# A decoder layer with top-2 experts: seven accumulator banks and two copying engines in the expert stage, and another order in the front steps

## The chip, the cores and the metric

The kernel runs on one core of one Trainium2 chip. The metric is device time in microseconds. Engines in the text: TensorE (PE), VectorE (DVE), ScalarE (ACT), GpSimd (POOL), and SP, which issues DMAs. The sequence of each engine is written out by hand; engines wait for one another with semaphores, each in its own program order.

## The reference, cut to what matters

x and ctx are 64 x 64 tokens of width 128. The first attention sums over earlier blocks of 64 tokens, and a sequence has only one, so it reduces to its bias, which the kernel adds; then come cross attention over each sequence of 64 and a mixture of 32 experts of which each token uses two.

```python
x = x + _L0_attn_ref(_layernorm(x), ...)
x = x + _L0_xattn_ref(_layernorm(x), ctx_1024, ctx_1024, Wq, bq, Wk, bk, Wv, bv)
x = x + _L0_ffn_ref(_layernorm(x), router_w, expert_weights)
# _L0_ffn_ref:
logits = jnp.einsum('bsh,eh->bse', x, router_w)
rw = jax.nn.softmax(logits, axis=-1).reshape(T, E)
vals, idx = jax.lax.top_k(rw, TOP_K)                       # TOP_K = 2, E = 32, T = 4096
w_masked = jnp.zeros_like(rw).at[jnp.arange(T)[:, None], idx].set(vals)
out_flat, _ = jax.lax.scan(lambda acc, we: (acc + x_flat * we[0][:, None] @ we[1], None), ...)
```

## The kernel before, in words

**Front steps.** The 4096 tokens are 32 tiles of 128, in 8 quads of 4 tiles. steps() runs i = 0 to 9 as a pipeline of three stages: in step i quad p = i has keys, values and scores computed, quad b = i - 1 its softmax, its product with v, the sum x2 and the router's logits, and quad d = i - 2 its two experts per token (max, max_index, hot, osum), the rank of each token within its expert (rk_ps, pick, ridx) and its normalised rows xn. GpSimd then scatters the rows of the quad to xrows in HBM, 8 scatters per quad (4 tiles x 2 experts), 64 in all. On TensorE a step is: keys into pCK, key bias into pS, transposes of prob into pPT, products with v into pO and pN, scores into pS, ranks into pR, value bias and v's tile products into pV, x2's transposes into pN, the logits into pR.

**Expert stage.** The tokens form two groups of 16 tiles (quads 0 to 3 and 4 to 7). For each group there are 64 chunks of 128 rows: the first 128 rows of each of the 32 experts, and 32 further ones that a table names (rows and expert). Four chunks are a piece, 256 KB: 16 pieces per group, 32 in all, even ones of first chunks (one load), odd ones of further chunks (four loads of 64 KB whose rows come from the table, and on TensorE experts read from it). A piece is loaded to one of eight buffers xc by SP, transposed by TensorE (turn_chunks) into pXQ or pCK, copied to xcT[0] or xcT[1] by DVE (chunks_T), multiplied by W_all (products) into pV or pPT, copied to yc by ACT and sent to yrows by a DMA that ACT issues (put). The transposes of a piece stand one ahead of the products of the piece before. ring_turn is four pieces, TURNS = 4 ring turns are a group. Turns 0 and 1 of group 0 are woven into steps 8 and 9 (r of steps()), turns 2 and 3 follow, and group 1 is a hardware loop of two passes of two turns (last_group). SP starts group g when all of its scatters have landed (scat[g]) and waits for the table (tab_done) before the further chunks.

**Around it.** On DVE counts, chunk_ends, chunk_tables and table_to_sbuf make the table of a group; row_shifts, row_shift_sums and chunk_places make yidx, the places in yrows from which each token's two results are gathered; gates and gate_sums make the gates. GpSimd waits for yidx and for all y transfers of group g, then issues the 32 gathers of the group; DVE adds the gated rows to xres and SP writes the output. These are the last instructions of GpSimd: its order is 64 scatters, then 64 gathers.

## Time and profile before

| | |
|---|---|
| runs shown | 220.66, 221.77, 228.58 us; median 221.77 |
| profiled execution | 220.63 us, its span 218.9 us |
| PE, DVE, ACT, POOL busy, share of the span | 57%, 58%, 36%, 58% |
| granted TensorE clock, mean | 0.841 |
| granted clock at 110 to 115, 115 to 120, 130 to 135, 135 to 140, 140 to 160 us | 0.67, 0.99, 0.50, 0.60, 1.00 |
| mean DMA share and rate, 134 to 165.5 us | 0.95, 268 GB/s |
| mean DMA share and rate, 78 to 105 us | 0.76, 227 GB/s |

The span runs from the first to the last instruction; the rest of the execution's time lies around it. Steps 0 to 7 of the front take up to 85 us, steps 8 and 9 with the first eight pieces up to 107 us, the other eight pieces of group 0 up to 126 us, group 1 up to 166 us, and from 166 us TensorE and ACT have nothing to do. A timeline row is: start, duration, engine, line, operation, output <- inputs, count, and in brackets how long the engine was idle before it and what ended that. A granted clock of 1.00 is 2.4 GHz and one of 0.50 is 1.2 GHz.

### The profile page before, as it was taken

Reading aid. Unit: us, or ns where it says so; the run is one execution under the profiler, and the core shown is the slowest. Engines: PE = TensorE matmul, PEld = TensorE weight load, DVE = VectorE, ACT = ScalarE, POOL = GpSimd, SP = SyncE. Lnnn points to the kernel's source line nnn. Section 1 sums busy time; section 2 is a strip of 40 time slices with the busy share of each in tenths; the row PEclk is TensorE's granted clock in tenths of the full one; section 3 lists DMA queues with packets and bytes.
Section 4 is the critical chain, followed back from the end, with each engine's and each line's share of the span. In section 5 each row is a group of like instructions: output and inputs, shape, how many; then the busy total and the mean of one; then the engine's idle time right before and its main releaser. Section 6 shows DMA issues by size and latency. Waiting matters only on the chain.

```text
span 218.9 us, 3869 instructions
## 1 busy us (share of the span) xinstructions
PE 123.9 (57%) x1067; PEld 99.7 (46%) x1068; DVE 127.3 (58%) x569; ACT 78.3 (36%) x183; POOL 126.6 (58%) x146
## 2 busy tenths in 40 slices
PE   0898787878788776969858913988940000000000
PEld 0556465656656555957757803977840000000000
DVE  0857797887969966846793785333587222222320
ACT  2446686676849384643312311342430000000000
POOL 5000008777777777777573007777777777777740
PEclk9999999999999999997979975799996555555555
DMA  6699999931111146899836895999988334241411
GB/s 181 166 324 264 325 413 375 335 128 58 48 48 64 50 139 186 252 287 269 252 113 183 235 272 160 263 292 346 262 223 229 85 70 96 52 104 48 108 36 48
DMA packets 58114, 40.42 MB, mean 185 GB/s; under 512 B 4304, under 2 KB 53744, under 8 KB 58096
## 3 DMA queue, kind: packets, MB, share of 16 engines
q1 hardware_dynamic: 36768, 23.08, 35.3%
q10 hardware_dynamic: 17232, 8.74, 13.7%
q0 software_dynamic: 4096, 8.40, 13.3%
q8 instruction: 8, 0.13, 0.3%
q14 instruction: 10, 0.08, 0.2%
HBM read 21.32 MB, written 18.87 MB: 184 GB/s over the span
## 4 chain that ended last, share of the span: by engine, by line
PE 42%; DVE 16%; POOL 15%; issue 10%; ACT 9%; DMA 4%; ACTq 1%; POOLq 1%; DVEq 0%
POOL yg L432 15%; PE pPT L874 7%; PE pV L874 7%; PE pV L966 4%; PE pR L979 3%; PE pXQ L836 3%; PE pV L962 3%; PE pO L923 3%; PE pCK L836 2%; DVE xcT L672 2%; PE pPT L836 2%; PE pS L931 2%; DMA pack_a<-in_pack_a 2%; ACT probT L490 2%; ACT xnT L517 2%
## 5 line engine op out<-in xcount | busy, mean ns | idle before, releaser
L421 POOL DMA_INDIRECT xrows<-xn,ridx x64 | 63.2, 988 | 50.7 <-DVE ridx L775 32.1
L432 POOL DMA_INDIRECT yg<-yrows,yidx x64 | 60.6, 947 | 32.7 <-issue 18.9
L815 DVE SCALAR_TENSOR_TENSOR xres<-yg,gate,xres 128x128 f32<-128x128 f32 x64 | 18.0, 346 | 35.4 <-DMA yg<-yrows,yidx 35.1
L874 PE MATMUL pV<-W_all,xcT 128*128 128x128 f32 (+1 forms) x128 | 19.9, 306 | 10.7 <-DVE xcT L672 10.7
L874 PEld LDWEIGHTS pV<-W_all,xcT 128*128 128x128 f32 x128 | 18.0, 217 | 11.7 <-issue 8.9
L874 PE MATMUL pPT<-W_all,xcT 128*128 x128 | 19.2, 296 | 4.6 <-DVE xcT L672 2.3
L874 PEld LDWEIGHTS pPT<-W_all,xcT 128*128 128x128 f32 x128 | 16.7, 204 | 7.2 <-issue 7.2
L470 ACT ACTIVATE yc<-pV 128x512 f32<-128x512 f32 x16 | 9.6, 597 | 25.3 <-PE pV L874 23.6
L672 DVE COPY xcT<-pXQ 128x512 f32<-128x512 f32 x16 | 11.0, 688 | 11.7 <-PE pXQ L836 11.4
L672 DVE COPY xcT<-pCK 128x512 f32<-128x512 f32 x16 | 11.0, 685 | 8.4 <-PE pCK L836 7.5
L470 ACT ACTIVATE yc<-pPT 128x512 f32<-128x512 f32 x16 | 9.5, 594 | 17.2 <-PE pPT L874 17.2
L640 DVE BATCH_NORM_STATS2 stats<-xres 128x6 f32<-128x128 f32 x64 | 13.9, 280 | 0.3
L496 ACT ACTIVATE xn<-xres,nmr,rstd 128x128 f32<-128x128 f32 x32 | 13.1, 483 | 0.9 <-ACT yc L470 0.5
L979 PE MATMUL pR<-prep,xnT 128*128 128x32 f32 x64 | 8.6, 279 | 6.9 <-ACT xnT L517 6.9
L979 PEld LDWEIGHTS pR<-prep,xnT 128*128 128x128 f32 x64 | 7.7, 191 | 8.8 <-ACT xnT L517 8.8
L836 PE MATMUL pXQ<-ident,xc 128*128 128x128 f32 x64 | 11.1, 302 | 0.0
L900 PE MATMUL pCK<-ctxT,prep 128*128 128x512 f32 x16 | 10.2, 727 | 0.4 <-ACT prep L461 0.4
L966 PEld LDWEIGHTS pV<-pack_b,ctxT 128*128 128x128 f32 x64 | 8.6, 208 | 3.8 <-issue 3.8
L966 PE MATMUL pV<-pack_b,ctxT 128*128 128x128 f32 x64 | 10.2, 307 | 0.0
L836 PE MATMUL pCK<-ident,xc 128*128 128x128 f32 x64 | 10.1, 283 | 0.1
L923 PE MATMUL pO<-v,probT 128*128 128x129 f32 x48 | 7.4, 291 | 4.8 <-ACT probT L490 4.8
L693 DVE MAX8 top<-logit 128x8 f32<-128x32 f32 x32 | 3.8, 180 | 10.3 <-ACT logit L522 10.3
(136 smaller groups left out, 237.9 us busy)
## 6 DMA issues: line engine op xcount, KB each, us to landing
yrows<-yc ACTq DMA_DIRECT2D x32, 256.0 KB, 3.5
xrows<-zeros SPq DMA_DIRECT2D x2, 2048.0 KB, 13.6
xc<-xrows SPq DMA_DIRECT2D x16, 256.0 KB, 3.9
xc<-xrows SPq DMA_DIRECT2D x64, 64.0 KB
out<-xres SPq DMA_DIRECT2D x8, 256.0 KB, 2.3
xrows<-xn,ridx POOLq DMA_INDIRECT x64
yg<-yrows,yidx POOLq DMA_INDIRECT x64, 2.5
ctxT<-in_ctx_T SPq DMA_DIRECT2D x3, 256.0 KB, 4.1
```

The source lines that it names most:

```text
L421: pool.indirect_dma_start(xrows[q // GQ], bass.IndirectOffsetOnAxis(ap=ridx[:, t, k:k + 1], axis=0), xn[:, t, :], None).then_inc(scat[q // ...
L432: pool.indirect_dma_start(yg[:, t, k, :], None, yrows[g], bass.IndirectOffsetOnAxis(ap=yidx[:, t, k:k + 1], axis=0)).then_inc(yg_in[q][k], 16)
L470: act.activation(yc[s][:, :, :], pY[s % 2][:, :].rearrange("p (c d) -> p c d", c=LC), ACT.Copy).then_inc(yc_done, 1)
L496: last = act.activation(xn[:, t, :], xres[:, t, :], ACT.Identity, bias=nmr[:, j:j + 1], scale=rstd[:, 1, i * TQ + j:i * TQ + j + 1])
L640: last = dve.bn_stats(stats[:, w, j, :], xres[:, q * TQ + j, :])
L672: dve.tensor_copy(xcT[s % 2][:, :], pT[s % 2][:, :]).then_inc(xcT_done, 1)
L815: last = dve.scalar_tensor_tensor(xres[:, t, :], yg[:, t, k, :], gate[:, t, k:k + 1], xres[:, t, :], ALU.mult, ALU.add)
L836: last = pe.transpose(dst[:, j * P:(j + 1) * P], src[:, j, :], ident[:, :])
L874: last = pe.matmul(pY[s % 2][:, j * D:(j + 1) * D], xcT[s % 2][:, j * P:(j + 1) * P], W_all[:, ds(cols[j], D)], start=True, stop=True)
L923: last = pe.matmul(pv_t[j], probT[:, j * P:(j + 1) * P], v[:, j, :], start=True, stop=True)
L966: last = pe.matmul(pV[:, j * D:(j + 1) * D], ctxT[:, t * P:(t + 1) * P], wvT, start=False, stop=j == TQ - 1)
L979: last = pe.matmul(lg_ps[:, j, :], xnT[:, j * P:(j + 1) * P], r_T, start=True, stop=True)
```

## The change

1. **Front step, TensorE and ACT.** x2's transposes come ahead of v's tile products (the value bias stays ahead of both), and ACT copies xnT ahead of v.
2. **Front step, DVE.** sdiff comes ahead of the search for the eight largest logits.
3. **Banks.** From piece 4 on transposes go round pXQ, pCK, pS, pO and products round pV, pPT, pN (four and three banks); xcT has four buffers. Pieces 0 to 3, beside the last front steps, keep the old two and two.
4. **Two copying engines.** From piece 4 on DVE copies the transposed even pieces (dve_copy) and ACT the odd ones (act_copy), each with a semaphore of its own.
5. **Order.** Piece 3's products move from step 8 to step 9; step 9 has transposes 4, 5, 6 and products 3 and 4 ahead of its ranks. In group 0 transposes then run two pieces ahead (n + 2), in group 1 three (AHEAD = 3). DVE takes one piece of table work between two copies; row_shifts(0) to chunk_places(0) go from ahead of piece 8's copy to behind piece 14's.
6. **No loop.** Group 1 is written out on all engines, so its offsets are constants.

On TensorE, in every front step (here a middle one), before:

```order
L956 MATMUL pR<-osum,before 128x128
L962 MATMUL pV<-bv_parts,ones_b 128x512 x3
L966 MATMUL pV<-pack_b,ctxT 128x128 x4
L836 MATMUL pN<-ident,xres 128x128 x4
L979 MATMUL pR<-prep,xnT 128x32 x4
```

The same place in the changed kernel:

```order
L982 MATMUL pR<-osum,before 128x128
L988 MATMUL pV<-bv_parts,ones_b 128x512 x3
L861 MATMUL pN<-ident,xres 128x128 x4
L996 MATMUL pV<-pack_b,ctxT 128x128 x4
L1007 MATMUL pR<-prep,xnT 128x32 x4
```

The transposes of x2 (pN) have moved over the four tile products of v.

On ACT, in the steady expert stage of group 0, before (yc is the copied product):

```order
L470 ACTIVATE yc<-pV 128x512
L473 DMA yrows<-yc 128x4x128
L470 ACTIVATE yc<-pPT 128x512
L473 DMA yrows<-yc 128x4x128
L470 ACTIVATE yc<-pV 128x512
```

The same engine in the changed kernel:

```order
L478 ACTIVATE xcT<-pO 128x512
L468 ACTIVATE yc<-pV 128x512
L472 DMA yrows<-yc 128x4x128
L468 ACTIVATE yc<-pPT 128x512
L472 DMA yrows<-yc 128x4x128
L478 ACTIVATE xcT<-pCK 128x512
```

One copy of transposed rows (xcT) now stands ahead of every second put.

On DVE, where the second group's row shifts stand, before (behind the last copy of group 0, and ahead of the first of group 1):

```order
L672 COPY xcT<-pCK 128x512
L605 TENSOR_TENSOR pick_all<-hot,shift 128x1024
L609 TENSOR_REDUCE rshift<-pick_all 128x32
L618 TENSOR_SCALAR exp_i<-ridx 128x32
L619 CAST exp_f<-exp_i 128x32
```

The same work in the changed kernel (copies 18, 20 and 22 of group 1):

```order
L687 COPY xcT<-pS 128x512
L620 TENSOR_TENSOR pick_all<-hot,shift 128x1024
L687 COPY xcT<-pXQ 128x512
L624 TENSOR_REDUCE rshift<-pick_all 128x32
L687 COPY xcT<-pS 128x512
L633 TENSOR_SCALAR exp_i<-ridx 128x32
```

What was one block between two groups is now taken apart by copies of group 1.

The diff, cut to its core:

```diff
-        xcT = [sb(f"xcT{i}", [P, LC * P]) for i in range(2)]
+        xcT = [sb(f"xcT{i}", [P, LC * P]) for i in range(4)]
-        pT = [pXQ, pCK]
-        pY = [pV, pPT]
+        def t_bank(n):
+            return [pXQ, pCK][n % 2] if n < FRONT_PIECES else [pXQ, pCK, pS, pO][n % 4]
+        def y_bank(n):
+            return [pV, pPT][n % 2] if n < FRONT_PIECES else [pV, pPT, pN][n % 3]
...
+            def act_copy(n):
+                act.wait_ge(xcT_ps, n + 1)
+                act.wait_ge(y_ps, n - 3)
+                act.activation(xcT[n % 4][:, :], t_bank(n)[:, :], ACT.Copy).then_inc(xcT_act_done, 1)
...
+                if i == NQ:
+                    put(0)
+                    put(1)
+                if i == NQ + 1:
+                    put(3)
+                    act_copy(5)
...
+            for n in range(5, 2 * PIECES):
+                if n + 2 < 2 * PIECES and n % 2 == 1 and (n + 2) // PIECES == n // PIECES:
+                    act_copy(n + 2)
+                if n % PIECES == 0:
+                    act_copy(n + 1)
+                put(n)
...
+            dve_copy(12)
+            table_to_sbuf(1)
+            dve_copy(14)
+            row_shifts(0)
+            row_shift_sums()
+            chunk_places(0)
+            dve_copy(16)
...
             for i, p, b, d, a in steps():
+                if i == NQ:
+                    chunks_T(0)
+                    chunks_T(1)
...
+                if i == NQ + 1:
+                    products(3)
+                    for n in range(4, 4 + AHEAD):
+                        chunks_T(n)
+                    products(4)
...
+            for n in range(5, PIECES):
+                if n + 2 < PIECES:
+                    chunks_T(n + 2)
+                products(n)
+                if n == 11:
+                    table_rows(1, None)
+            for n in range(AHEAD):
+                chunks_T(PIECES + n)
+            for n in range(PIECES, 2 * PIECES):
+                if n + AHEAD < 2 * PIECES:
+                    chunks_T(n + AHEAD)
+                products(n)
```

## Rows read from the trace of the kernel before

**Rows 1.** Timeline of GpSimd: start us, us, instruction, [idle before <-releaser]

```profile
33.00 1.14 POOL L421 DMA_INDIRECT xrows<-xn,ridx  x1 [29.57 <-DVE ridx L775]
...
106.75 1.79 POOL L421 DMA_INDIRECT xrows<-xn,ridx  x1 [2.24 <-DVE ridx L775]
...
116.42 0.96 POOL L421 DMA_INDIRECT xrows<-xn,ridx  x1 [0.30 <-issue]
...
130.91 0.98 POOL L432 DMA_INDIRECT yg<-yrows,yidx  x1 [13.53 <-DMA yrows<-yc]
...
166.06 0.94 POOL L432 DMA_INDIRECT yg<-yrows,yidx  x1 [0.30 <-DMA yrows<-yc]
...
209.78 0.94 POOL L432 DMA_INDIRECT yg<-yrows,yidx  x1 [0.30 <-issue]
```

**Rows 2.** Timeline of one front step (step 5 into 6), TensorE and DVE

```profile
56.21 0.66 PE L836 MATMUL pPT<-ident,prob 128*128 128x128 f32 x4 [0.52 <-ACT prob L480]
...
59.81 0.34 DVE L759 SCALAR_TENSOR_TENSOR xres<-pN,rinv,xres 128x128 f32<-128x128 f32 x1
...
61.09 1.16 PE L966 MATMUL pV<-pack_b,ctxT 128*128 128x128 f32 x8
...
63.43 1.08 PE L979 MATMUL pR<-prep,xnT 128*128 128x32 f32 x8 [0.74 <-ACT xnT L517]
...
64.85 0.47 DVE L693 MAX8 top<-logit 128x8 f32<-128x32 f32 x4 [1.37 <-ACT logit L522]
...
66.58 0.66 PE L836 MATMUL pPT<-ident,prob 128*128 128x128 f32 x4
```

**Rows 3.** Timeline of step 8 and the start of step 9 on TensorE

```profile
85.68 0.60 PE L836 MATMUL pCK<-ident,xc 128*128 128x128 f32 x4
...
87.44 0.66 PE L836 MATMUL pPT<-ident,prob 128*128 128x128 f32 x4 [1.16 <-ACT prob L480]
...
96.97 1.15 PE L874 MATMUL pPT<-W_all,xcT 128*128 x8 [0.18 <-issue]
```

**Rows 4.** Timeline of the steady expert stage (group 1)

```profile
141.06 1.15 PE L874 MATMUL pPT<-W_all,xcT 128*128 x8
...
142.25 0.60 ACT L470 ACTIVATE yc<-pPT 128x512 f32<-128x512 f32 x1 [1.03 <-PE pPT L874]
...
143.02 0.39 ACTq L473 DMA_DIRECT2D yrows<-yc  x1
...
144.03 1.15 PE L874 MATMUL pPT<-W_all,xcT 128*128 x8
```

**Rows 5.** Timeline: SP's issues of loads, and TensorE waiting for one

```profile
75.50 0.38 SPq L367 DMA_DIRECT2D xc<-xrows  x1
...
85.23 0.43 SPq L367 DMA_DIRECT2D xc<-xrows  x1
...
88.10 0.43 SPq L367 DMA_DIRECT2D xc<-xrows  x1
...
119.62 0.38 SPq L367 DMA_DIRECT2D xc<-xrows  x1
...
126.16 0.66 PE L836 MATMUL pCK<-ident,xc 128*128 128x128 f32 x4
```

**Rows 6.** Timeline: DVE's row shifts, and the two long waits of TensorE

```profile
106.49 1.22 DVE L605 TENSOR_TENSOR pick_all<-hot,shift 128x1024 f32<-128x1024 bf16 x1
...
111.85 2.08 PE L874 MATMUL pV<-W_all,xcT 128*128 128x128 f32 x8 [2.21 <-DVE xcT L672]
...
134.74 2.07 PE L874 MATMUL pV<-W_all,xcT 128*128 x8 [7.93 <-DVE xcT L672]
```

**Rows 7.** Timeline and chain: last products of group 0, last store of group 1

```profile
124.49 1.15 PE L874 MATMUL pPT<-W_all,xcT 128*128 x8 [0.36 <-issue]
...
162.69 3.17 DMA yrows<-yc
```

**Rows 8.** Five microseconds of group 1: busy us by engine, TensorE clock, DMA share, GB/s

```profile
145.00:150.00 5.00, 3.68 (x30) 3.14 (x28) 1.36 (x3) 1.79 (x3) 3.77 (x5) 1.00 1.07 327
```

More of the change, by code:

```diff
@@ L509, in _ @@
                     add_proj_bias_T(a)
-                piece(put, 0, r, 2)
+                if i == NQ:
+                    put(2)
+                if b is not None:
+                    act.wait_ge(xnT_ps, b + 1)
+                    act.activation(xnT[:, :], pN[:, :], ACT.Copy).then_inc(xnT_done, 1)
                 if p is not None:
@@ L677, in _ @@
             norm_aggr(0)
-            for i, p, b, d, a, r in steps():
+            for i, p, b, d, a in steps():
                 lo, hi = norm_blocks(i)
@@ L869, in products @@
+            def products(n):
+                g, m, further = where(n)
+                wait_copied(pe, n)
+                wait(pe, yc_done, 4 if n == 4 else n - 2 if n > 4 else n - 1)
+                if not further:
+                    cols = [(m * LC + j) * D for j in range(LC)]
                 else:
                     _, cols = nc.values_load_multi_w_load_instructions(
-                        ctab_i[0:1, g, 1, ds(m * LC, LC)], engines=(pe.engine,), min_val=0, max_val=(E - 1) * D,
+                        ctab_i[0:1, g, 1, m * LC:(m + 1) * LC], engines=(pe.engine,), min_val=0, max_val=(E - 1) * D,
@@ L872, in products @@
                         skip_runtime_bounds_check_because="the table's experts are clamped to the last one")
                 for j in range(LC):
-                    last = pe.matmul(pY[s % 2][:, j * D:(j + 1) * D], xcT[s % 2][:, j * P:(j + 1) * P],
+                    last = pe.matmul(y_bank(n)[:, j * D:(j + 1) * D], xcT[n % 4][:, j * P:(j + 1) * P],
                                      W_all[:, ds(cols[j], D)], start=True, stop=True)
                 last.then_inc(y_ps, 1)
-            def chunk_turns(g, turns, table_of=None):
-                loads = [(r, s) for r in turns for s in range(RING)]
-                piece(turn_chunks, g, *loads[0])
-                for this, after in zip(loads, loads[1:]):
-                    piece(turn_chunks, g, *after)
-                    piece(products, g, *this)
-                    if table_of is not None and after == loads[RING - 1]:
-                        table_rows(table_of, None)
-                piece(products, g, *loads[-1])
@@ L968, in _ @@
                     last.then_inc(v_ps, 1)
-                if b is not None:
-                    pe.wait_ge(x2_done, b + 1)
-                    transposes(pN, xres[:, tiles(b), :]).then_inc(xnT_ps, 1)
-                piece(turn_chunks, 0, r, 3)
-                piece(products, 0, r, 2)
+                if i == NQ:
+                    chunks_T(3)
+                    products(2)
                 if b is not None:
```

206 lines of the change are left out of this document (101 added, 105 removed).

## The prediction

> **What bounds the kernel now.** I read the chain of work first, then GpSimd's rows in order of time, then backwards from there. GpSimd issues 64 scatters and 64 gathers, each about 0.95 us plus 0.30 us until the next [rows 1]. The reader should see two unbroken streams. The scatters run from 33.00 us; only the last eight wait, 2.24 us, for ridx from DVE, and the last starts at 116.42. The gathers run from 130.91 (after a wait of 13.53 us for the y transfers of group 0) to 209.78: 63 steps in 78.87 us, 1.252 us each [rows 1]. The chain of work names a y transfer of group 1 in front of the gather at 166.06, but that gather waited 0.30 us like all others. It is about the 29th, still one of group 0; the first of group 1 is the 33rd, at 130.91 + 32 x 1.252 = 171.0. Group 1's last y transfer went out at 162.69 and landed at 165.86 [rows 7], so group 1 has 5 us to spare. The end is therefore the start of the gathers + 88.0 us (218.9 - 130.91). What sets that start is the last y transfer of group 0: its product ends at 124.49 + 1.15 = 125.64, then come ACT's copy and the DMA, and the gather starts 5.3 us behind the product [rows 1, 7]. The whole question is how much earlier the last product of group 0 ends, and whether something later becomes late instead.
>
> **Front steps.** One step is 10.37 us (66.58 - 56.21, between the transposes of prob) [rows 2]. In it TensorE waits twice for work that this change moves. After v's tile products (61.09) and x2's transposes it waits 0.74 us for ACT's copy xnT, which itself stands behind ACT's copy of v. After the change x2's transposes start at about 61.1, ACT copies xnT at about 61.8 to 62.4 while the v products run, and the logits follow these products at 61.09 + 0.47 + 1.07 = 62.6 instead of 63.43: 0.8 us. x2 is ready in time: its last DVE row is at 59.81 [rows 2]. Second, DVE's sdiff now stands ahead of the eight-largest search, so it doesn't wait for the logit copy (1.37 us idle at 64.85); sdiff, prob and prob's transposes were a chain, with 0.52 us of TensorE idle at 56.21. ACT still does prob behind the logit copy, so of this edit I take 0.5. Together 1.3 us a step. Bounds: 0.8 (the wait for xnT alone) and 1.4; below that DVE, busy about 8.4 us of a step, becomes the limit. Step 1 gives 0.8; steps 2 to 7 I count at 1.2 each, since DVE's tables in step 6 hold step 7: TensorE is through step 7 about 8 us earlier, at 77.2 instead of 85.2 (the transposes of piece 1 follow at 85.68) [rows 2, 3].
>
> **Where that goes.** Scatters can't follow: first ridx comes 1.3 us earlier (step 1 and half of step 2), so they start at 31.7; their pace is GpSimd's own. The first 56 take (106.75 - 2.24 - 33.00) = 71.5 us, and since ridx of the last eight is now ready 8 us earlier (below), the 2.24 us go too: last scatter ends at 31.7 + 71.5 + 10.6 = 113.8 instead of 117.4. SP's first load of group 0 stood at 75.50, 42.5 us behind the first scatter [rows 1, 5]: now 74.2. Piece 1's table is ready by then. In group 1 a pair's second load landed 6.5 us behind the pair's first issue (119.62 to 126.16, where TensorE waited for it); unrolled it is 0.8 less, so piece 1 lands between 79.9 and 80.7, and I take 80.0 [rows 5]. TensorE, in order, takes both transposes (n = 0, 1) at the head of step 8, reaches them at 77.2 and **stands there 2 to 3 us**: they end at 80.5 instead of 86.28 [rows 3]. Of 8 us, 5.8 arrive.
>
> **Step 8 to the last product of group 0.** In step 8 TensorE waited 1.16 us for prob, which is done now (-1.2). The wait for xnT, behind put(2) on ACT, stays; products(3) leave the step. Step 9 then starts at 80.5 + (96.97 - 86.28) - 1.2 = 90.0 instead of 96.97: -7.0 [rows 3]. In step 9 ridx of the last quad hangs on max, copy 4 (0.69), index search, rank products, pick: about 7.5 us (before, with two more copies and two product groups in between, 9.0), so 97.5; TensorE waits there for pick as before, then counts (0.56) and is at products(5), end about 99.5. From there 10 pieces to the last product. The steady rows show 2.97 us for two pieces on TensorE (141.06 to 144.03), so more banks can't make the pieces faster than 1.49; they only take away stalls: above all the 2.21 us at 111.85 behind the row shifts on DVE [rows 4, 6]. ACT becomes nearly the bound: two puts of 1.18 us (copy 142.25, DMA issue to 143.41) and one transposed copy. That copy by ACT is not in the trace; the same size from PSUM takes ACT 0.60 us (142.25), and with 0.1 us to its next it gives 3.06 us a pair, 1.53 a piece [rows 4]. Bounds: 1.49 (TensorE) and 1.91 (below). 99.5 + 15.3 = 114.8, plus 1 us for a stretch at half clock: after the idle time at 111.85 eight matmuls took 2.08 us where steady ones take 1.15 [rows 4, 6]. So 115.8 instead of 125.64, gathers from 115.8 + 5.3 = 121.1 instead of 130.91: **-9.8 us**. DVE keeps one copy and one piece of table work per pair, less than the two copies and the table piece that it has now in the same time, so this is hidden. The row shifts and places of group 0 (106.49 until 111.1, 4.6 us [rows 6]) now come behind copy 14, which is about 8 us ahead of the last landing: hidden, and if not, the gathers wait by the difference.
>
> **Group 1.** Its loads start 2.2 us behind the last scatter: 116.0 (before 119.62). They are unrolled, so a pair of pieces costs SP 2.9 us as in group 0 (85.23 to 88.10) and not about 3.7 as in the loop [rows 5]. TensorE now takes four transposes (16 to 19) before product 16, so waits for piece 19, the second of the second pair: 116.0 + 2.9 + 5.7 = 124.6. Sixteen pieces at 1.53 plus 1.5 for half clock end at 150.6; landing 4.0 later, 154.6. It is needed at 121.1 + 40.1 = 161.2. The 7.93 us that DVE cost at 134.74 [rows 6] and everything else saved in group 1 is worth nothing: it turns into slack. Taking group 1 as it was (119.62 to 165.86, 46.2 us) it would land at 162.2, 1.0 us late.
>
> Sum: 218.9 - 9.8 = 209.1 span; the profiled execution took 220.63, 1.7 more than its span, so **210.8 us**. The median of the runs shown is 221.77 (one of three is 228.58), 1.1 above the profiled one; a measured median may lie as much above my number.
>
> **A rule against it.** In the saturated part of group 1 the DMA engines moved 327 GB/s at a share of 1.07, the most of any such stretch [rows 8]. A piece is 256 KB in and 256 KB out, a gather 64 KB per 1.25 us (52 GB/s): (327 - 52) leaves 1.91 us a piece, above TensorE's 1.49. In group 1 that still ends in time: 16 x 1.91 = 30.5 from 116.0, plus about 6 for the first load and last store, 152.5. In group 0 the loads run up to eight pieces ahead, so behind products(5) nearly only stores are left and I don't charge it.
> The Trainium skill, page "SBUF — State Buffer", section "A bandwidth-pool intuition that's wrong (but worth ruling out)", says that HBM to one NeuronCore is about 358 GB/s and so usually the end-to-end limit. By that figure my estimate is 524 KB / (358 - 52) = 1.7 us a piece, and the time 1.7 us above my sum; by this case's rows it would be 1.91.
>
> **Rivals.**
> 1. *The pieces of group 0 are paced by DMA or by ACT's strict order, 1.91 us*: 10 x 0.38 = 3.8 more, 214.6 us. For it: the share of 1.07 [rows 8], and ACT's two puts and copy behind one another. Against: TensorE ran at 1.49 beside gathers, loads and stores [rows 4].
> 2. *The front saving does not arrive*: DVE holds the steps at about 9.6, or the loads land at 83 and TensorE stands at the head of step 8. Then only the 1.2 of step 8 and the stalls of group 0 (2.2, and 0.5 of the rest) come: gathers from 127.0, 216.7, and with a cold clock 218. Against: DVE's idle 1.37 us per step [rows 2].
> 3. *Slower*: the earlier start puts gathers, loads, stores on the DMA engines at once; y of group 1 land late and gathers 33 to 64 wait. It decides from the point where group 1 takes over 45.2 us (161.2); to be 2% slower its first gather must go 4.4 us behind today's 171.0, so the last landing at 175, 59 us of group 1 against 46.2 now. Time 226. Nothing in the rows does this.
> 4. *Better than the sum*: no stall at the head of step 8, pieces at 1.49: gathers from 117.5, 207. The floor is the end of the scatters (113.8): 203.5.
>
> **Chances.** The sum as worked out 0.55, rival 1 0.20, rival 4 0.10, rival 2 0.11, rival 3 0.04. I predict 210.8, range 206 to 217.5 (rivals 4 and 1 inside, most of 2 outside). About 2%, 4.4 us, is what a measurement here tells from no change: below 217.3 is faster. The sum, rivals 1 and 4 and a little of rival 2 give faster 0.86, the rest of rival 2 and the near end of rival 3 same 0.11, slower 0.03.
>
> **What would show it.** Right: first gather at 119 to 123 with unbroken gathers behind; steps of about 9.0 us; a TensorE wait for a load of xc at the head of step 8; copies 16 to 19 ahead of product 16 and a cold clock there; last y of group 1 before 161. Wrong: gathers with gaps in their second half, scatters that wait for ridx, ACT busy without idle and TensorE waiting for xcT or yc in every piece.

## The result, and the profile after

The changed kernel took 207.88 us, median of 4 runs (205.81 to 210.58), the kernel before 224.3 us in the runs beside it (220.66 to 228.58): ratio 0.937, 95% interval 0.921 to 0.952, faster. Predicted were 210.8 us, range 206 to 217.5. Medians here are over all runs; the ratios and their intervals take only runs within 1.5% of a kernel's fastest. The profiled execution took 205.81 us, its span 203.8 us; the sum of the prediction had a span of 209.1 us.

| | before | after |
|---|---|---|
| span of the profiled execution | 218.9 | 203.8 |
| PE, DVE, ACT, POOL busy, share of the span | 57%, 58%, 36%, 58% | 59%, 58%, 42%, 62% |
| granted TensorE clock, mean | 0.841 | 0.822 |

GpSimd in the timeline of the changed kernel, answering to [rows 1]:

```profile
30.11 1.14 POOL L417 DMA_INDIRECT xrows<-xn,ridx  x1 [26.64 <-DVE ridx L795]
...
111.35 0.95 POOL L417 DMA_INDIRECT xrows<-xn,ridx  x1 [0.30 <-DMA yrows<-yc]
113.39 0.98 POOL L428 DMA_INDIRECT yg<-yrows,yidx  x1 [1.09 <-DMA yrows<-yc]
...
155.96 1.03 POOL L428 DMA_INDIRECT yg<-yrows,yidx  x1 [2.04 <-DMA yrows<-yc]
```

The last eight scatters wait for nothing any more. The first gather comes 17.5 us earlier than before, where I had 9.8. It now stands 1.09 us behind the last scatter, still released by a y transfer; rows that follow one another unbroken are 0.30 us apart, so the floor that the prediction named under rival 4 is 0.8 us away. The row at 155.96 is gather 33, the first of group 1. It waits 2.04 us for group 1's y transfers: the slack that I gave group 1 isn't there.

The front on TensorE, DVE and SP (timeline of the changed kernel), answering to [rows 2, 3, 5]:

```profile
48.98 0.66 PE L861 MATMUL pPT<-ident,prob 128*128 128x128 f32 x4
...
58.19 0.64 PE L861 MATMUL pPT<-ident,prob 128*128 128x128 f32 x4
...
67.11 0.69 PE L922 MATMUL pS<-ctxT,prep 128*64 128x64 f32 x16 [1.37 <-DVE score L698]
...
68.90 0.66 PE L861 MATMUL pPT<-ident,prob 128*128 128x128 f32 x4 [0.96 <-ACT prob L485]
...
72.17 0.38 SPq L367 DMA_DIRECT2D xc<-xrows  x1
...
77.14 0.63 PE L861 MATMUL pXQ<-ident,xc 128*128 128x128 f32 x4
...
78.21 0.66 PE L861 MATMUL pCK<-ident,xc 128*128 128x128 f32 x4 [0.44 <-DMA xc<-xrows]
...
88.73 1.16 PE L902 MATMUL pPT<-W_all,xcT 128*128 x8
```

A front step takes 9.21 us (58.19 - 48.98) where it took 10.37, and no row at xnT has a wait. Step 6 into 7 still takes 10.71 us (68.90 - 58.19): TensorE waits 1.37 us for DVE, which makes the table of group 0, and 0.96 us for prob. At the head of step 8 it waits 0.44 us for the load of piece 1.

The end of group 0, on TensorE and DVE, answering to [rows 6, 7]:

```profile
94.75 1.06 PE L902 MATMUL pN<-W_all,xcT 128*128 x8
...
97.41 1.06 PE L902 MATMUL pPT<-W_all,xcT 128*128 x8
98.30 0.60 PE L861 MATMUL pS<-ident,xc 128*128 128x128 f32 x4
98.74 1.06 PE L902 MATMUL pN<-W_all,xcT 128*128 128x128 f32 x8
...
105.22 1.22 DVE L620 TENSOR_TENSOR pick_all<-hot,shift 128x1024 f32<-128x1024 bf16 x1
...
108.01 1.15 PE L902 MATMUL pV<-W_all,xcT 128*128 x8 [0.32 <-issue]
```

Between product 5 (94.75) and product 15 (108.01) TensorE never waits for a copy: 13.26 us for ten pieces, 1.33 us each. A set of transposes takes 0.44 us to the next instruction (98.30 to 98.74) and a set of products 0.89 (97.41 to 98.30), with no idle time ahead of either. The row shifts on DVE lie behind copy 14 and no copy or product waits for them.

Group 1, TensorE and ACT, answering to [rows 4, 5]:

```profile
113.59 0.39 SPq L367 DMA_DIRECT2D xc<-xrows  x1
...
116.47 1.12 PE L861 MATMUL pXQ<-ident,xc 128*128 128x128 f32 x4 [7.32 <-DMA xc<-xrows]
...
122.13 1.12 PE L861 MATMUL pO<-ident,xc 128*128 128x128 f32 x4 [1.04 <-DMA xc<-xrows]
123.04 1.91 PE L902 MATMUL pPT<-W_all,xcT 128*128 128x128 f32 x8
...
135.69 0.60 ACT L468 ACTIVATE yc<-pPT 128x512 f32<-128x512 f32 x1 [1.51 <-DMA yrows<-yc]
...
137.31 0.66 PE L861 MATMUL pO<-ident,xc 128*128 128x128 f32 x4 [0.96 <-DMA xc<-xrows]
```

The windows of it (busy us of PE, PEld, DVE, ACT, POOL; granted clock; DMA share; GB/s), answering to [rows 8]:

```profile
130.00:135.00 5.00, 4.98 (x44) 4.66 (x43) 4.57 (x14) 2.88 (x5) 3.78 (x5) 1.00 1.10 319
135.00:140.00 5.00, 3.46 (x25) 2.75 (x24) 1.46 (x3) 2.29 (x5) 3.78 (x5) 1.00 1.13 333
140.00:145.00 5.00, 4.68 (x36) 4.15 (x37) 1.01 (x2) 2.98 (x5) 3.78 (x5) 1.00 1.08 332
```

From the first load (113.59) to the issue of the last store (150.78) group 1 takes 37.2 us, 43.1 before (119.62 to 162.69). Product 16 comes 9.5 us behind the first load, at half clock. From 130 us on the DMA engines are full (share 1.08 to 1.13, 319 to 333 GB/s), and TensorE waits for loads and ACT for its y buffers.

### The profile page after: what moved, and what is told of

The parts are those of the page before. It is cut to its first block, busy times and chain, and to the rows that moved or that the text cites. A ratio compares the mean times of both kernels' runs of the same rounds, so it can differ in the third digit from the quotient of the medians.

```text
span 203.8 us, 3679 instructions
## 1 busy us (share of the span) xinstructions
PE 119.9 (59%) x1067; PEld 98.2 (48%) x1067; DVE 119.0 (58%) x555; ACT 86.0 (42%) x197; POOL 127.1 (62%) x146
## 3 DMA queue, kind: packets, MB, share of 16 engines
q1 hardware_dynamic: 36768, 23.08, 37.7%
## 4 chain that ended last, share of the span: by engine, by line
PE 32%; POOL 17%; DMA 14%; DVE 10%; issue 10%; ACT 7%; SPq 6%; ACTq 1%; POOLq 1%; DVEq 0%
POOL yg L428 14%; DMA xc<-xrows 5%; SPq L373 4%; PE pPT L902 4%; DMA yrows<-yc 3%; PE pV L902 3%; PE pN L902 3%; POOL xrows L417 3%; ACT yc L468 2%; DMA xrows<-xn,ridx 2%; DMA pack_a<-in_pack_a 2%; PE pCK L917 2%; PE pV L996 2%; PE pO L940 2%; DVE xres L778 2%
## 5 line engine op out<-in xcount | busy, mean ns | idle before, releaser
L428 POOL DMA_INDIRECT yg<-yrows,yidx x64 | 61.4, 959 | 22.0 <-issue 18.9
L687 DVE COPY xcT<-pXQ 128x512 f32<-128x512 f32 x9 | 6.2, 689 | 17.0 <-PE pXQ L861 15.9
L902 PE MATMUL pPT<-W_all,xcT 128*128 (+1 forms) x96 | 14.0, 293 | 1.8 <-ACT xcT L478 1.0
L902 PE MATMUL pV<-W_all,xcT 128*128 128x128 f32 (+1 forms) x88 | 11.9, 278 | 0.4 <-issue 0.3
L902 PEld LDWEIGHTS pV<-W_all,xcT 128*128 128x128 f32 x88 | 10.7, 192 | 0.8 <-issue 0.8
L861 PE MATMUL pXQ<-ident,xc 128*128 128x128 f32 x36 | 6.5, 309 | 7.4 <-DMA xc<-xrows 7.3
L902 PE MATMUL pN<-W_all,xcT 128*128 (+1 forms) x72 | 10.5, 293 | 0.1
L687 DVE COPY xcT<-pS 128x512 f32<-128x512 f32 x7 | 4.8, 690 | 8.9 <-PE pS L861 8.9
L517 ACT ACTIVATE scaled<-pS,rstd 128x64 f32<-128x64 f32 x32 | 7.4, 314 | 5.7 <-PE pS L948 5.7
L902 PEld LDWEIGHTS pN<-W_all,xcT 128*128 128x128 f32 x72 | 9.6, 208 | 0.3 <-issue 0.3
L940 PEld LDWEIGHTS pO<-v,probT 128*128 128x128 f32 x48 | 6.6, 207 | 6.5 <-ACT probT L495 6.5
L478 ACT ACTIVATE xcT<-pCK 128x512 f32<-128x512 f32 x7 | 4.2, 597 | 12.7 <-PE pCK L861 10.1
```

What stands on the lines that cost most here:

```text
L428: pool.indirect_dma_start(yg[:, t, k, :], None, yrows[g], bass.IndirectOffsetOnAxis(ap=yidx[:, t, k:k + 1], axis=0)).then_inc(yg_in[q][k], 16)
L687: dve.tensor_copy(xcT[n % 4][:, :], t_bank(n)[:, :]).then_inc(xcT_dve_done, 1)
L902: last = pe.matmul(y_bank(n)[:, j * D:(j + 1) * D], xcT[n % 4][:, j * P:(j + 1) * P], W_all[:, ds(cols[j], D)], start=True, stop=True)
L940: last = pe.matmul(pv_t[j], probT[:, j * P:(j + 1) * P], v[:, j, :], start=True, stop=True)
```

## The experiments

Twelve experiments ran (the last is the changed kernel again), in three lots on three chips; the kernel before had medians of 225.9, 226.5 and 226.2 us beside them. That is 4 us above the three runs which the prediction had, and the profiled 220.63 us was one of its quicker executions. In the table "P15" is the start of group 0's last product and "gather" the first gather, both in the profiled run, "group 1" the time from its first load to the issue of its last store. These three come from one execution each: the changed kernel itself has 37.2 and 36.4 in the last column.

| kernel | median (lowest to highest) | P15 | gather | group 1 |
|---|---|---|---|---|
| before (first profile) | 224.3 (220.66 to 228.58) | 124.49 | 130.91 | 43.1 |
| changed (first profile) | 207.88 (205.81 to 210.58) | 108.01 | 113.39 | 37.2 |
| e1 front moves undone | 222.08 (218.03 to 223.77) | 123.43 | 129.94 | 37.4 |
| e2 front moves alone | 216.15 (212.89 to 218.84) | 117.93 | 125.26 | 40.9 |
| e3 one copying engine | 207.55 (206.23 to 213.17) | 112.68 | 118.06 | 37.2 |
| e4 four banks | 208.23 (205.80 to 210.02) | 112.93 | 118.03 | 37.0 |
| e5 shorter lead in group 1 | 206.17 (205.31 to 208.87) | 108.54 | 113.61 | 36.5 |
| e6 gates and Exp early | 208.02 (203.88 to 208.17) | 112.86 | 118.01 | 35.6 |
| e7 gathers held | 243.52 (one run) | 109.94 | 153.99 | 35.3 |
| e8 filled waits | 208.48 (206.65 to 211.83) | 112.41 | 120.16 | 36.7 |
| e9 front undone, filled | 214.44 (212.39 to 217.65) | 118.81 | 125.84 | 37.7 |
| e10 places back | 214.35 (210.32 to 215.93) | 118.00 | 124.67 | 38.2 |
| e11 e5 and e6 together | 207.02 (205.76 to 208.03) | 110.64 | 115.88 | 36.9 |
| e12 changed, once more | 207.22 (205.34 to 208.34) | 112.83 | 117.93 | 36.4 |

**e1: the front moves undone.** In the changed kernel, the three edits in words:

```diff
 # tensor: x2's transposes again behind v's tile products
 # scalar: the copy of xnT again behind that of v
 # vector: sdiff again behind the four max
```

> The changed kernel with the three front moves undone (x2's transposes behind v's tile products, the copy of xnT behind that of v, sdiff behind the four max). My theory: a front step is 10.4 us again instead of 9.2, TensorE enters step 8 at about 85 instead of 77, the last product of group 0 starts at about 116 instead of 108.0, the first gather at about 121 instead of 113.4 and is no longer right behind the scatters; the rest of the span behind it stays 88.4, so span about 209.5 and time about 211.5. Rival (the scatters are the bound, so the front moves are worth only the earlier first scatter, 30.1 against 33.0): first gather at 116.4, time 208.7. Rival 2 (the front moves do nothing beside the rest): 206.

Measured 222.08 us, ratio to before 0.989 (0.947 to 1.032). All three expectations are missed. Prob's transposes of step 7 are where my theory has them, 6.85 us later than in the changed kernel (75.75 against 68.90), but the last product comes 15.4 us later. Most of the rest is the clock:

```profile
75.75 0.66 PE L861 MATMUL pPT<-ident,prob 128*128 128x128 f32 x4 [1.20 <-ACT prob L485]
...
82.57 2.08 PE L992 MATMUL pV<-pack_b,ctxT 128*128 128x128 f32 x8
...
90.17 1.12 PE L861 MATMUL pPT<-ident,prob 128*128 128x128 f32 x4 [0.32 <-ACT prob L485]
```

```profile
78.00:84.00 6.00, 6.00 (x40) 4.30 (x40) 4.00 (x19) 1.50 (x6) 3.83 (x5) 0.50 0.63 183
84.00:90.00 6.00, 5.17 (x24) 4.37 (x22) 1.61 (x10) 2.58 (x7) 4.78 (x5) 0.50 0.72 217
```

Behind the waits of step 7 TensorE is at half clock until about 93 us, though busy in all of the 6 us from 78 to 84; v's products take 2.08 us instead of 1.16. Step 8 (75.75 to 90.17) takes 14.4 us where the changed kernel takes 9.8. The kernel before has the same front order and nearly the same waits ahead of prob in step 7 (0.35 and 1.20 us, in e1 0.36 and 1.20) and kept 1.00 there in its profile, so half clock doesn't follow from the order alone.

**e2: the front moves alone**, in the kernel before, the same three edits the other way.

> The kernel before with only the three front moves. My theory: the saving of about 8 us through step 7 goes straight through step 8 and 9, first gather at about 123 instead of 130.9, span 211, time 212.7, ratio 0.96. Rival (the saving is lost where TensorE waits for the loads of the first pieces, which come not before the scatters of group 0 are out): first gather at 126 to 127, time 216 to 217.

Measured 216.15 us, ratio 0.964 (0.928 to 0.999): between the two, 9.8 us below before by the medians. TensorE is at step 7's transposes of prob at 70.63 instead of 77.53, and at piece 1's with a wait of 0.38 us for its load. The first gather comes at 125.26: 5.7 us of the 6.9 arrive. The median is the rival's, but not by the rival's cause, as TensorE stands only 0.38 us for the load; 6.6 us are still there at the last product, and 0.9 us go between it and the gather.

**e3 and e4: one copying engine; four banks.**

```diff
 # e3
-eng.wait_ge(xcT_act_done, ...)      act_copy(n) for odd n
+eng.wait_ge(xcT_dve_done, n + 1)    dve_copy(n) for every n
 # e4
-[pXQ, pCK, pS, pO][n % 4]   [pV, pPT, pN][n % 3]
+[pXQ, pCK][n % 2]           [pV, pPT][n % 2]
```

> The changed kernel with every copy of xcT on VectorE (as before), seven banks kept. My theory: VectorE carries 0.69 us more for each second piece beside group 1's tables, the last product of group 0 starts about 1 to 1.5 us later (109 to 109.5), first gather at 114.5, group 1 no slower since VectorE is idle there and ScalarE is relieved of 0.6 us in two pieces: time 206.5 to 207.5. Rival (the second copying engine carries the gain of the expert stage): pieces of group 0 at 1.9 us, last product at 112 or later, time 210.

> The changed kernel with two banks for transposes and two for products (pS, pO and pN unused in the expert stage), copies still by both engines and xcT in four buffers. My theory: in the steady part a piece takes 1.5 to 1.6 us instead of 1.33 to 1.48, as TensorE waits for the copy of two pieces back; last product of group 0 at 109.5 to 110.5, first gather at 115 to 116; group 1 is paced by DMA and stays; time 207 to 208.5. Rival (the banks carry the gain of the expert stage): waits of TensorE for copies or for yc in every piece, pieces of 1.9, time 211 or more. Rival 2 (the banks are worth nothing): 206.

Measured 207.55 and 208.23 us, ratios 0.933 (0.912 to 0.954) and 0.931 (0.898 to 0.964), against 207.88 and (e12) 207.22 of the changed kernel. P15 stands 4.7 to 4.9 us behind the first profile's, which looks like a cost, but e12 has it at the same place without any edit. In the pieces little or nothing is lost; from product 5 to product 15 e3 takes 12.72 us, where I had expected 1 to 1.5 us more than in the changed kernel, e4 13.65 and e12 13.22:

```profile
101.29 1.06 PE L906 MATMUL pV<-W_all,xcT 128*128 128x128 f32 x8
102.62 1.06 PE L906 MATMUL pPT<-W_all,xcT 128*128 x8
...
103.95 1.06 PE L906 MATMUL pN<-W_all,xcT 128*128 128x128 f32 x8
```

The rows are e3's products 6, 7 and 8: 1.33 us a piece. e4's products 7, 8 and 9 stand at 101.94, 103.27 and 104.60, the same pace, where I had expected 1.5 to 1.6. So neither the second copying engine nor the three further banks is worth anything that these runs can tell, each with the other in place. The two were not taken out together, and the longer lead of the transposes, the four buffers xcT and the unrolled loops were not taken out at all. The Trainium skill, page "Perfetto Trace Analysis", section "Matmul Optimizations", advises to use all eight PSUM banks; here four in the expert stage did as well as seven (1.33 us a piece with both).

**e10: group 0's row shifts and places back** where the kernel before has them.

```diff
+row_shifts(0); row_shift_sums(); chunk_places(0)
 dve_copy(6)
 ...
 dve_copy(14)
-row_shifts(0); row_shift_sums(); chunk_places(0)
 dve_copy(16)
```

> The changed kernel with group 0's row shifts and places (4.3 us of VectorE) back behind step 9 and ahead of the next copy, where the kernel before has them. Neither the banks nor the second copying engine were worth much, so my theory is that this place is what the expert stage gained from: copy 6 comes 4.3 us later, TensorE stands 3 to 4 us before product 6, last product of group 0 at 112 where the clock is as in the changed kernel's profile, first gather at 117, median 3 us above the changed kernel. Rival (the three pieces of lead and ScalarE's copies hide it): 108 to 109 and no change.

Measured 214.35 us, ratio 0.963 (0.946 to 0.980); e12 beside it has 207.22, ratio 0.942 (0.934 to 0.951).

```profile
98.97 1.22 DVE L620 TENSOR_TENSOR pick_all<-hot,shift 128x1024 f32<-128x1024 bf16 x1
...
103.97 1.18 PE L902 MATMUL pV<-W_all,xcT 128*128 128x128 f32 x8 [3.14 <-DVE xcT L687]
...
105.80 1.91 PE L902 MATMUL pPT<-W_all,xcT 128*128 x8
...
118.00 1.16 PE L902 MATMUL pV<-W_all,xcT 128*128 x8 [0.73 <-issue]
```

The rival falls. TensorE waits 3.14 us for copy 6, then works at half clock (1.91 us for the next product set), and P15 comes 5.2 us later than in e12, which has the same timing up to product 5 (99.34 and 99.61). The first gather comes 6.7 us later (124.67 against 117.93): from the issue of the last store to the gather e10 takes 4.85 us and e12 3.22, and in e10 that store (119.82) stands wholly behind the first loads of group 1, which start at 115.48, while in e12 it goes out ahead of them; whether the loads slow it wasn't tested. The medians differ by 7.1 us, 4 more than I expected, the ratios by 2.1% of the kernel before, 4.6 us. No run of e10 is as fast as the slowest of e12 (210.32 against 208.34), though the two intervals overlap a little. This is the part of the expert stage that pays.

**e9: e1 with its waits filled.** One and two sets of four transposes of the identity into pPT, ahead of step 7's waits for score and for prob:

```diff
+if i == 7: fill(pPT, 1)
 wait(pe, score_done, p)
 ...
+if i == 7: fill(pPT, 2)
 pe.wait_ge(prob_done, b + 1)
```

> The first experiment (changed kernel, three front moves undone) with filler transposes on TensorE in step 7: one set ahead of the wait for score, two ahead of that for prob. Question: undoing the front cost 14 us, and only 7 of them lay in the steps; the rest came after them, where the granted clock was 0.50 from 77 to 93 us. My theory: that stretch follows the idle time of step 7; with it filled TensorE is at full clock until the head of step 8, step 8 (prob to prob) takes 10 to 11 us instead of 14.4, the last product of group 0 starts at 116 to 118 instead of 123.4, median 215 to 217 instead of 222. Rival (the clock falls at the next idle time anyway): the cold stretch moves a few us back, last product behind 121, median 220 or more.

Measured 214.44 us, ratio 0.968 (0.954 to 0.982): 7.6 us less than e1 (222.08), by twelve useless transposes. The two ran on different chips; their runs don't overlap (217.65 the slowest of e9, 218.03 the fastest of e1), the intervals of their ratios do. The windows:

```profile
72.00:78.00 6.00, 5.09 (x48) 3.79 (x47) 5.63 (x44) 2.98 (x8) 4.70 (x5) 1.00 0.30 100
78.00:84.00 6.00, 4.98 (x51) 3.63 (x49) 4.28 (x24) 4.08 (x12) 4.48 (x6) 1.00 0.31 94
```

The clock stays at 1.00, step 8 takes 9.92 us (77.64 to 87.56), P15 comes at 118.81, 0.8 us behind my upper bound, in a run that began 1.9 us later than e1's (prob of step 2 at 26.56 against 24.66). So by the medians the front moves are worth 14.9 us where half clock follows without them (222.08 - 207.22), and 7.2 us where it is kept away (214.44 - 207.22). By the ratios (0.989, 0.968 and 0.942 for e12) it is about 10 and 6 us.

**e8: the changed kernel with its waits filled**, three and two sets in step 7 and 15 sets between product 15 and transpose 16.

> The changed kernel with filler transposes of the identity on TensorE at two places where it waits: three and two sets of four in step 7 (ahead of the waits for score and for prob) and 15 sets between product 15 and transpose 16. My theory: a good part of the spread between runs (205.8 to 210.6) is the stretch of half clock that follows the idle time of step 7 (5 us long in one run, 9 to 12 in others) and the one at the head of group 1. With fillers the granted clock stays at 1.00 at 66 to 80 us, transposes 16 to 19 take 0.66 instead of 1.12 and product 16 comes 1 to 2 us sooner; the last product of group 0 starts at 107 to 108 in every run; median about 205 instead of 207.9. Rival (the clock falls whatever TensorE does there, or costs nothing since the work waits for loads): clock 0.5 in the same stretches and median 207 to 208.

Measured 208.48 us: no gain where I had expected 205, and P15 at 112.41 instead of 107 to 108; the rival's time by another way. The fillers do keep the clock at 1.00 through 78 us, and product 16 at full clock:

```profile
76.54 0.63 PE L861 MATMUL pXQ<-ident,xc 128*128 128x128 f32 x4 [1.36 <-DMA xc<-xrows]
...
78.59 0.66 PE L861 MATMUL pCK<-ident,xc 128*128 128x128 f32 x4 [1.42 <-DMA xc<-xrows]
...
79.85 1.91 PE L907 MATMUL pV<-W_all,xcT 128*128 128x128 f32 x8
...
121.97 1.06 PE L907 MATMUL pPT<-W_all,xcT 128*128 128x128 f32 x8
```

But TensorE then waits 1.36 and 1.42 us for the first two loads, and half clock follows there: the idle time has moved to a place that no filler covers. It comes again at 90 to 96 us, behind a wait of 2.04 us for xnT; the changed kernel waits 2.00 us there and kept 1.00. Product 16 at full clock changes group 1 by nothing (36.7 us). That filler was too long, though: transpose 16 starts behind it, 6.7 us behind the first load (113.21 to 119.95) where the changed kernel takes 2.9, and product 16 comes 8.8 us behind that load instead of 9.5. The two fillers were in one kernel; their places are read apart, their sum in the median is not.

**e5, e6, e11: a shorter group 1.** e5 puts product 16 behind transposes 16 and 17, e6 moves gates() ahead of dve_copy(16) and the Exp behind put(15), e11 does both:

```diff
 # e5
-chunks_T(16..18); then chunks_T(n + 3), products(n)
+chunks_T(16), chunks_T(17), products(16), chunks_T(18), products(17), chunks_T(19), chunks_T(20), products(18), ...
 # e6
-if n == PIECES + 11:   # ScalarE's Exp behind put(27)
+if n == PIECES - 1:    # behind put(15)
```

> The changed kernel with product 16 behind transposes 16 and 17 instead of behind 16 to 19 (the lead grows from two to three pieces later). My theory: group 1 takes 41.6 us from its first load (113.59) to its last landing (155.19) because its DMA queues stand partly idle while TensorE makes four pieces of transposes first, each behind its load; product 16 starts about 3 us earlier behind the first load (6.5 instead of 9.4), and group 1 ends 1.5 to 3 us sooner, at 39 to 40 us after its first load. Where the first gather comes right behind the scatters, gather 33 then waits 0 instead of 2.0 us: fastest run 203.8 to 204.5. Rival (group 1 is paced by the bytes of loads, stores and gathers alone): its length stays at 41 to 42 us.

> The changed kernel with the gates' two VectorE operations and ScalarE's Exp of 1.08 us moved from the middle of group 1 into the time in which both engines wait for group 1's first load. My theory: the last product waits for ScalarE (0.99 us) which stands between its puts since the Exp; without it the last put of group 1 comes 1.0 us sooner, group 1 takes 40.5 us instead of 41.6, and gather 33 waits 1.0 us less: fastest run about 204.8, and nothing where the gathers start later than 4.5 us behind the scatters. Rival (group 1 is paced by the DMA engines, ScalarE catches up anyway): length 41.6, time unchanged.

> The changed kernel with both changes to group 1: product 16 behind transposes 16 and 17, and gates and Exp before group 1. Alone they made group 1 (first load to last store's issue) 36.5 and 35.6 us long, against 37.2. My theory: together 35.0 to 35.5, gather 33 never waits, a gain of up to 2 us over the changed kernel in runs whose first gather is at the scatters' end, and none in the others: fastest run 203.5 to 204, median 205.5 to 206.5 against 207 to 208 of the changed kernel on this chip. Rival (group 1 is paced by its bytes): 36.5 and no difference in the median.

Measured 206.17, 208.02 and 207.02 us, the last against 207.22 of e12 beside it (ratios 0.942, 0.934 to 0.949, and 0.942, 0.934 to 0.951): no difference. In e5 product 16 comes 6.0 us behind the first load instead of 9.5, and group 1 is 0.7 us shorter than in the first profile, but as long as in e12. The lead also stays a piece shorter to the end:

```profile
113.15 0.39 SPq L367 DMA_DIRECT2D xc<-xrows  x1
...
119.11 1.92 PE L902 MATMUL pPT<-W_all,xcT 128*128 128x128 f32 x8
...
122.32 1.22 DVE L620 TENSOR_TENSOR pick_all<-hot,shift 128x1024 f32<-128x1024 bf16 x1
122.39 1.96 POOL L428 DMA_INDIRECT yg<-yrows,yidx  x1 [0.30 <-issue]
...
135.00 0.66 PE L861 MATMUL pCK<-ident,xc 128*128 128x128 f32 x4 [1.66 <-DMA xc<-xrows]
...
155.61 0.94 POOL L428 DMA_INDIRECT yg<-yrows,yidx  x1 [0.30 <-issue]
```

What the head gains is given back in waits for loads of 1.24 and 1.66 us (131.80 and 135.00). Gather 33 no longer waits, as expected, but the 32 gathers ahead of it took 42.0 us (113.61 to 155.61) instead of the 40.1 of an undisturbed stream. All of that lies in three gathers that began beside large element-wise operations of DVE: 1.96 us at 122.39, in the rows above, and 1.72 and 1.11 us at 133.41 and 135.43 beside the two that begin the gates; the others take 0.94 to 0.99. So the table work and the gates, which now run beside the gathers, lengthen the stream that bounds the kernel, by 0.7 us in the first profile (one gather of 1.60 us at 122.17) and by 1.9 in e5. e6, which moves the gates ahead of group 1, has one such gather, of 1.25 us, in its profile. Its group 1 is 1.6 and 0.8 us shorter than in the two profiles of the changed kernel, and it has the lowest run of all, 203.88 us, but in e11 nothing of the shorter group is left (36.9). No version that beats the changed kernel by a measurable amount came out.

**e7: the gathers held** until group 1's last y is in HBM:

```diff
-pool.wait_ge(y_out[s], 16 * (PIECES // RING) * (g + 1))
+pool.wait_ge(y_out[s], 16 * (PIECES // RING) * NGRP)
```

> The changed kernel with all gathers held until the last y of group 1 is in HBM: shows how long group 1 takes without gathers beside it. Rival 1, contention: loads, stores and gathers share about 325 GB/s in the middle of group 1; without gathers' 52 GB/s the same 16 pieces end 2.5 to 4 us sooner (38 to 39 us from first load to last landing instead of 41.6) and the waits of TensorE for loads behind piece 20 and of ScalarE for yc vanish. Rival 2 (its head, i.e. four loads and transposes before product 16 at half clock, and the last pieces' chain set the length): 41 us or more also without gathers. I lean to about half: 39.5. The whole time is then about 113.4 + 40 + 88 = 243 and says nothing.

The last store in the chain of work, of the changed kernel and then of e7:

```profile
150.78 4.41 DMA yrows<-yc
```

```profile
150.86 2.31 DMA yrows<-yc
```

From first load to last landing group 1 takes 41.6 us in the changed kernel (113.59 to 155.19) and 37.65 in e7 (115.52 to 153.17): the gathers cost it 3.95 us, the upper end of rival 1 and twice what I leaned to. Half of it is in the pieces (37.2 against 35.3 us to the issue of the last store), half in the last landing (4.41 against 2.31 us). Against e12's 36.4 us the part in the pieces is 1.0 us, and e7 is one run. TensorE still waits for loads with no gather in flight (7.38 us at the head, 1.55 at piece 25), so rival 2 has a part in what is left.

**e12: the changed kernel once more.**

> The changed kernel once more, on the same chip as the three others, for its spread and a second profile. The three parts of a run that I take to vary: the first step (first transposes of prob at 23.5 or 25.3 us), the length of the half clock stretch behind step 7 (5 to 12 us), and whether the first gather comes at the end of the scatters. Expected: runs from 205.5 to 210.5, median 207.5, a profile whose last product of group 0 starts between 108 and 113, and gather 33 waiting only where the first gather comes within 2 us of the scatters' end.

Six runs from 205.34 to 208.34 us. The second profile (span 206.4) differs from the first in two stretches:

```profile
13.13 2.08 PE L996 MATMUL pV<-pack_b,ctxT 128*128 128x128 f32 x8
...
25.16 0.66 PE L861 MATMUL pPT<-ident,prob 128*128 128x128 f32 x4
...
81.52 1.09 PE L861 MATMUL pXQ<-ident,xc 128*128 128x128 f32 x4
```

```profile
72.00:78.00 6.00, 6.00 (x39) 4.31 (x40) 3.35 (x19) 2.57 (x8) 4.48 (x6) 0.50 0.41 121
78.00:84.00 6.00, 6.00 (x31) 6.00 (x30) 3.04 (x19) 2.57 (x7) 4.68 (x5) 0.50 0.71 209
```

v's products of step 0 take 2.08 us (1.16 in the first profile), so step 2's prob stands at 25.16 instead of 23.55: 1.6 us. And from 72 to 84 us the clock is 0.50, another 2.8 us until transpose 0 (81.52 against 77.14). P15 is 4.8 us later. It costs the span only 2.6 us, since the gathers then start behind group 1's floor: gather 33 does not wait (158.59).

## Why the prediction was right, and where it was not

| | predicted | first profile | e12 |
|---|---|---|---|
| transpose 0 starts (TensorE through step 7) | 77.2 | 77.14 | 81.52 |
| transpose 1 ends | 80.5 | 78.87 | 83.46 |
| step 9 starts (products 3) | 90.0 | 88.73 | 93.59 |
| products 5 end | 99.5 | 95.81 | 100.67 |
| last product of group 0 ends | 115.8 | 109.16 | 113.99 |
| first gather | 121.1 | 113.39 | 117.93 |
| gather 33 | 161.2 | 155.96 | 158.59 |
| span | 209.1 | 203.8 | 206.4 |

**What bounds it: right, but for the first profile's end.** The end is the start of the gathers + 88.0 us where gather 33 doesn't wait: 88.5 in e12 (206.4 - 117.93), 88.1 in e6 (206.1 - 118.01), up to 90.1 in e4 (208.1 - 118.03), where gathers run beside DVE's tables. In these the chain through group 0's last product was the right one to count. In the first profile the chain of work ends through gather 33, which waited for group 1, and goes back from there to the landing of the last scatters.

**Front steps: mechanism right, the last step too high.** Both waits went as described. The step shown saves 1.16 us (10.37 to 9.21), the four before it 1.34 to 1.57, so 1.37 on average against my 1.2 (five steps, 49.40 to 42.54). "TensorE is through step 7 about 8 us earlier" came out as 8.1 in the first profile, but 1.6 of it is the quicker step 0 of that run. Against the kernel before with the same slow step 0, e2 shows 6.9 us at step 7's prob and 6.3 at transpose 0 (85.21 against 78.88). What I counted too high is the last step, 6 into 7, where DVE's tables stand: 0.2 us (10.73 in e2 against 10.95) instead of 1.2.

**Head of step 8: failed in size.** "Stands there 2 to 3 us" was 0.44 us, 0.38 in e2. The load was as predicted: in e2 SP's first one went out at 73.91 (I had 74.2) and piece 1's transposes began at 79.89 (I had 80.0). TensorE was late: in e2 it reached the first transposes at 78.88 and not at 77.2, as the last step saved 0.2 us instead of 1.2 and half clock followed its waits (0.50 from 72 to 75 us). In the first profile both are 1.7 us earlier, by the quicker step 0; that transpose 0 stands at my 77.2 there is luck.

**Step 9: failed in size.** From products 3 to the end of products 5 I had 9.5 us; it took 7.1 in both profiles. Pick holds TensorE back for only 0.51 us, as ridx of the last quad comes 5.2 us behind max (89.14 to 94.30) and not 7.5.

**The pieces: the term that failed most.** I had 1.53 us a piece with "1.49 (TensorE)" as the lower bound, and 1 us of half clock; it was 1.33 and none, 13.4 us to the end of the last product instead of 16.3. The bound was the spacing of product sets in rows that hold idle time. Between the two of [rows 4], 141.06 and 144.03, stand (kernel before):

```profile
142.49 1.06 PE L874 MATMUL pV<-W_all,xcT 128*128 x8
143.38 0.60 PE L836 MATMUL pXQ<-ident,xc 128*128 128x128 f32 x4
```

The product set at 142.49 gives way to the next transposes after 0.89 us, and four transposes take 0.44 us where nothing waits, but the product set behind those at 143.38 starts only at 144.03, 0.65 us later; so does the one at 141.06, and each then takes 1.15 instead of 1.06. Without such waits a piece is 1.33 us, and the row at 142.49 could have told it. A spacing read where an engine waits isn't the engine's own pace. What took the short waits away isn't isolated: one copying engine (e3) and four banks (e4) keep 1.33, each with the longer lead and four buffers xcT. Rival 1 fell too: 1.33 at a DMA share of 0.95 to 1.08 (87 to 99 us, stores and loads of group 0).

**The place of the row shifts: right as a stall, far too small as a price.** I credited "the 2.21 us at 111.85". e10 prices it at 5.2 us at the last product, 6.7 at the first gather, and 7.1 us by the medians or 4.6 by the ratios: the stall itself is 3.14 us in the new order, and half clock, which follows it for about 3 us, adds 1.7. That the banks and the second engine "only take away stalls" was right, and there were none left for them to take: e3 and e4.

**Group 1: the step "worth nothing, slack" failed.** I let it end at 154.6 with 161.2 as the time it is needed. It ended at 155.19 (last store issued at 150.78, landed 4.41 us later), close to my number by two misses that cancel: it started 2.4 us earlier than I had it (113.59, not 116.0) and took 3.0 us longer (41.6, not 38.6). Since the gathers had moved up by 7.7 us more than I thought, it was needed at 153.5 and gather 33 waited 2.04 us. So the mechanism of rival 3 came true in small, in the same run as rival 4. Its own size, 1.53 a piece from TensorE, failed too: product sets 16 to 31 come every 1.72 us on average. The full DMA engines and the waits for loads and for y buffers say that DMA paces it, and e7 shows the gathers' part; e5 and e8, which start product 16 earlier behind the first load or at full clock, don't shorten it beyond e12's.

**Sum of the misses.** First gather 7.7 us earlier than predicted, gather 33 late by 2.0, the first 32 gathers 0.4 longer: span 5.3 us shorter (209.1 - 203.8), and 0.3 more around it. The median lies 2.9 us below my 210.8. The profiles of e3, e6, e10 and e12, which share the front, have half clock from 72 to 84 us, those of e2 and e5 like the first profile only for about 3 us, so a good part of the runs probably carries more of it than the first profile. Of it I had charged 1 us, in the wrong place. That the median came this close is in part luck: pieces 3 us quicker than my sum and a slack that wasn't there, beside half clock that the sum doesn't have.

**Where the time comes from**, by medians, each against the kernel before beside it: the front moves alone 9.8 us (e2); with banks, second copying engine, longer lead and unrolled loops, but the places as before, 11.8 (e10), so 2.0 more, which these runs don't tell from zero; with the places behind copy 14 18.9 (e12), so 7.1 more. By the ratios, of about 220 us, the same three are 8, 8 and 12.7 us, so the place is 4.6. In the other order the expert stage alone gives only 3.9 (e1, 2.4 by the ratio), as half clock takes back what it gains, and 11.7 with step 7's waits filled (e9, 7.0 by the ratio). The parts don't add up without the clock.

## What to carry to other kernels

Move table work on a copying engine to where nobody waits for its next copy before you buy banks or a second engine: the place was worth 4.6 to 7 us, three banks and a second engine nothing that can be told. Look also at what that work will then run beside: here it ran beside the gathers, which bound the kernel, and lengthened some of them. Price a stall with the half clock that can follow it, and read an engine's pace only from rows without idle time ahead. When the bound moves up to a floor, compute at once by how much the next stage's slack shrinks: the stage that had 5 us to spare was 2 us late.

## What the runs showed of the hardware

- TensorE fell to half clock behind waits of 1.37 and 0.96 us that were 1.8 us apart (first profile, 67 to 69 us), and stayed there for about 3 us (70 to 73) in that run and for about 13 us in another of the same kernel (e12, 71 to 84 us; behind waits of 1.36 and 0.95 us), busy without a gap from 72 us on. In e1 it was about 17 us (76.5 to 93.5), behind waits of 0.36 and 1.20 us; the kernel before, with the same front order and waits of 0.35 and 1.20 us, kept 1.00 in its profile. When it comes back I can't say from these runs.
- Filling 1 to 2 us of waits with useless transposes gained 7.6 us in e9, where waits of 0.69, 0.74 and 1.17 us in the 10 us behind them did no harm (clock 1.00), and nothing in e8, where two waits for loads of 1.36 and 1.42 us, 2.1 us apart, came in their place.
- The gathers' pace is not fixed: 32 of them took 39.96 us in e7 (153.99 to 193.95), with no loads and stores of group 1 beside them, and 42.0 us in e5. The difference is in three gathers that began while DVE ran an element-wise operation (TENSOR_TENSOR) of about 1.2 us: each ended 0.81 us behind DVE's operation (122.32 + 1.22 + 0.81 = 122.39 + 1.96) instead of 0.94 to 0.99 us behind its own start. The scatters show the same, 2.00 us instead of 0.95 at 105.26 in the first profile beside the row shifts at 105.22, and 1.79 us at 106.75 before, beside those at 106.49 [rows 1, 6]. Beside DVE's reductions of 1.2 us no gather got longer.
- At a share of 1.08 to 1.13 the DMA engines moved 319 to 333 GB/s in group 1, with the gathers in it. The 358 GB/s of the Trainium skill, page "SBUF — State Buffer", section "A bandwidth-pool intuition that's wrong (but worth ruling out)", by which I had 1.7 us a piece, wasn't reached there. In the front steps the profile shows more than that, 377 GB/s from 30 to 40 us at a share of 1.05. Group 1's pieces came every 1.72 us on average (product 16 at 123.04, product 31 at 148.90: 25.86 us for 15), nearer to that estimate than to 1.91, as its first pieces were loaded ahead.
